# One addition of GpSimd put behind two products in each step of a state-space stage

## What was changed

In each GpSimd step but the first of a group, `add_square(n - 1, 0)` moves from ahead of the two products of the second half, `weigh(n, k, 2)` and `weigh(n, k, 3)`, to behind them, where `add_square(n - 1, 1)` already stands. Semaphores and their counts stay as they are.

```diff
                 if not first:
                     gate_half(g, j - 1, 1 - k, 1)
                 decayed_inputs(n, k)
-                if not first:
-                    add_square(n - 1, 0)
                 weigh(n, k, 2)
                 weigh(n, k, 3)
                 if not first:
+                    add_square(n - 1, 0)
                     add_square(n - 1, 1)
                 gate_half(g, j, k, 0)
```

## The program it belongs to

```python
proj = jnp.einsum('bsd,ed->bse', x, in_proj_w)         # gate 8192, hs+B+C 10240, dt 128
hBC  = silu(conv1d(hBC, conv_w, K=4) + conv_b)         # depthwise, causal
Y_diag = jnp.einsum('bzlhn,bzshn,bhzls,bzshp->bzlhp', Cc, Bc, L, xch)
Y_off  = jnp.einsum('bzlhn,bzhpn,bhzl->bzlhp', Cc, prev, jnp.exp(A_cum))
Y = (Y_diag + Y_off).reshape(b, s, H, P) + hs * D[None, None, :, None]
g = y * jax.nn.silu(gate)
gg = g.reshape(b, s, G, INTER // G)                    # G = 8 groups of 1024 channels
var = jnp.mean(gg * gg, axis=-1, keepdims=True)
out = (gg * jax.lax.rsqrt(var + EPS)).reshape(b, s, INTER) * norm_w
return jnp.einsum('bsi,oi->bso', out, out_proj_w)
```

## Baseline

| | |
|---|---|
| time, median of 3 runs | 2545.55 us (2542.51 to 2549.62) |
| profiled execution: its own time, its span | 2549.62 us, 2548.1 us |
| busy of the span: PE, VectorE, ScalarE, GpSimd | 95%, 66%, 56%, 50% |
| L2121, running sum of squares, 128 instructions | 163.5 us, 1277 ns each |
| L2103, products g_t, 256 instructions | 367.3 us, 1456 ns each |
| PE busy in the stretches of 165 us from 1305 to 2130 us | 163.75 or 163.76 us each |
| GpSimd and VectorE busy in the same stretches | 91.66 to 95.11 us, 117.56 to 122.29 us |
| PE waiting for g_t, from 1140 to 2470 us | 7.4 us, 2 times |
| PE waiting for the sum of squares, same stretch | 5.5 us, once |
| VectorE waiting for the sum of squares (L1912) | 17.2 us, 8 times, longest 7.2 us |
| VectorE waiting for ScalarE's first tap (L1884) | 145.7 us, 62 times |

### Its profile

One profiled execution on the slowest core, in us unless ns is written; L12 is line 12 of the kernel. 1 busy time (PEld: TensorE's weight loads), 2 busy tenths in 40 slices (PEclk: granted clock), 3 DMA queues, 4 the chain that ended last, 5 costly groups with the idle time before them and its releaser, 6 DMA issues. The chain is left out here.

```text
span 2548.1 us, 50024 instructions
## 1 busy us (share of the span) xinstructions
PE 2409.7 (95%) x14783; PEld 1220.0 (48%) x14783; DVE 1670.4 (66%) x2278; ACT 1431.3 (56%) x2074; POOL 1286.4 (50%) x1258
## 2 busy tenths in 40 slices
PE   5799999999999996889999999999999999999979
PEld 2244444444444442445555455555555555554544
DVE  4365565566656564677667678577677676776856
ACT  3355555555555552277557377376475574673742
POOL 2245545555555552138348167175383481671751
PEclk7899999999999997999999999999999999999979
DMA  4678888888888885045336155154153351451620
GB/s 113 206 210 245 233 239 245 242 233 236 248 240 232 241 232 155 1 123 147 73 89 147 37 123 132 33 140 107 52 146 74 88 146 45 117 139 29 142 54 34
DMA packets 398198, 367.31 MB, mean 144 GB/s; under 512 B 248930, under 2 KB 284338, under 8 KB 398146
## 3 DMA queue, kind: packets, MB, share of 16 engines
q1 hardware_dynamic: 365474, 252.87, 40.2%
q0 software_dynamic: 32672, 113.79, 13.7%
HBM read 178.86 MB, written 81.79 MB: 102 GB/s over the span
## 5 line engine op out<-in xcount | busy, mean ns | idle before, releaser
L1519 PE MATMUL bank<-xT_hi,w_pair 128*128 128x512 f16 x2048 | 630.7, 379 | 2.0 <-DVE conv L1884 2.0
L2103 POOL TENSOR_TENSOR g_t<-acum_slot,cb_diag 128x512 f32<-128x512 f32 x256 | 367.3, 1456 | 372.5 <-ACT acum_slot L1726 372.5
L948 ACT ACTIVATE probs<-bank 128x512 f32<-128x512 f32 x512 | 304.9, 597 | 355.5 <-PE bank L866 350.8
L1884 DVE SCALAR_TENSOR_TENSOR conv<-bank,chan,conv 128x510 f32<-128x510 f32 (+2 forms) x480 | 351.0, 745 | 177.3 <-ACT conv L1697 150.5
L1519 PE MATMUL bank<-xT_lo,w_pair 128*128 128x512 f16 x1024 | 388.1, 379 | 0.0
L1000 DVE TENSOR_REDUCE neg_max<-bank 128x2 f32<-128x512 f32 x512 | 324.1, 685 | 92.6 <-PE bank L846 92.3
L1519 PEld LDWEIGHTS bank<-xT_hi,w_pair 128*128 128x128 f16 x2048 | 201.0, 98 | 238.4 <-issue 9.4
L1657 PE MATMUL bank<-wout,gated_h 128*128 128x512 f16 x1024 | 306.7, 381 | 3.2 <-DVE gated_l L2081 2.5
L986 DVE SCALAR_TENSOR_TENSOR q_l<-bank,q_h 128x512 f16<-128x512 f32 x128 | 87.7, 686 | 196.8 <-ACT q_h L921 196.6
L864 PE MATMUL bank<-q_a,key_a 128*128 128x512 f16 x512 | 196.3, 383 | 10.9 <-issue 7.0
L833 PE MATMUL bank<-xT_hi,rope_h 128*128 128x512 f16 x512 | 195.0, 381 | 11.0 <-DVE rope_l L978 9.1
(11 more groups left out here) (214 smaller groups left out, 4230.7 us busy)
## 6 DMA issues: line engine op xcount, KB each, us to landing
acum_slot<-acum_rows SPq DMA_DIRECT2D x128, 512.0 KB, 4.2
pair_raw<-_L_attn_b_in_proj_w_dram POOLq DMA_DIRECT2D x64, 512.0 KB, 5.8
pair_cut<-w_pair POOLq DMA_DIRECT2D x64, 512.0 KB, 3.6
rope_raw<-in_L_attn_a_Wq_rope_dram SPq DMA_DIRECT2D x64, 256.0 KB, 5.4
out_raw<-L_attn_b_out_proj_w_dram POOLq DMA_DIRECT2D x64, 256.0 KB, 6.6
q_b<-q_h SPq DMA_DIRECT2D x128, 128.0 KB, 2.3
q_a<-q_h SPq DMA_DIRECT2D x128, 128.0 KB, 2.4
q_a<-q_l SPq DMA_DIRECT2D x128, 128.0 KB, 2.6
```

What stands on the lines that cost most here:

```text
L948: nc.scalar.activation(probs[u][:, :, :].rearrange("p e q -> p (e q)"), st_bank[u % 2][:, :], ACT.Exp, scale=EXP_SCALE).then_inc(exp_done, 1)
L1519: last = nc.tensor.matmul(proj_bank(r, z, h)[:, :], x, w_, start=i == 0, stop=i == len(passes) - 1)
L1884: nc.vector.scalar_tensor_tensor(acc[:, :, back:], src[:, :, 0:256 - back], chan[:, ds(t0, 1), 3 - back], acc[:, :, back:], ALU.mult, ALU. ...
L2103: nc.gpsimd.tensor_tensor(g_t[u][:, :], acum_k[k][:, e, h * HALF:(h + 1) * HALF], cb_diag[:, 4 * h:4 * h + 4, :].rearrange("p t l -> p (t ...
```

## A guess before measuring

The prediction took TensorE to set the pace in the state-space stage, busy 163.75 us in most stretches of 165. It summed added costs of 1 + 2 + 0.8 to about 3.5 us and forecast 2549 us, range 2543 to 2558.

## Timing with the edit

Slower: a run takes 1.0% more time than it did.

| | before | after |
|---|---|---|
| time, median | 2547.59 us (2542.51 to 2550.13) | 2573.21 us (2570.17 to 2576.22) |
| ratio, 95% interval | | 1.010 (1.008 to 1.012) |
| profiled execution: its own time, its span | 2549.62 us, 2548.1 us | 2578.36 us, 2576.8 us |
| g_t (L2103), mean | 1456 ns | 1460 ns |
| sum of squares (L2121), mean | 1277 ns | 1535 ns |

A forecast was written before the change was run, and what follows sets the result against it.

The forecast's parts named there:

- a margin missed by a few tenths of a microsecond in every regular step: State-space stage: the 0.1 us left before TensorE's second outputs block is missed in every regular step; slower, chance 0.22.
- this very chain: Regular steps: the later addition frees y later, skip waits for it, and the second outputs block needs skip's bank read.
- 0.1 us of room: Regular steps: skip would end at 1551.58 and the second outputs block start at 1551.68, leaving 0.1 us.
- the failed step: Regular steps, second outputs block: 0.02 us allowed in each of 49 steps for the later skip, 1 us.
- the program's last step: No projections cover the wait there; skip runs to 2458.2 and the outputs block starts about 0.8 us after 2457.52.
- the idle time for the shift: VectorE in regular steps: its shift of 1.3 us fits in the 2.33 us it idles for ScalarE afterwards.
- 1, 2 and 0.8 us: Forecast costs: 1 us over 49 regular steps, 2 us at most in seven tails, 0.8 us in the program's last step.
- The saving: g_t's products ready about 1.25 us earlier in 56 of 64 steps; claimed to help no regular step.
- The tails: Ends of groups: VectorE reaches the tail's skip about 0.3 us after 1582.96; seven tails give 2 us at most.
- The strongest rival named: VectorE and GpSimd meet less, g_t's pair loses its extra microsecond, about 2544 us; faster was given 0.07.

## Afterwards

### Why the prediction was wrong

**What it forecast.** 2549 us, no measurable change (range 2543 to 2558), with a chance of 0.22 for slower, for a margin missed by a few tenths of a microsecond in every regular step. Measured were 2573.21 us against 2547.59 us, a ratio of 1.010 (1.008 to 1.012). The margin was missed in just that way, but the range did not hold even that: 0.28 us in each of 48 steps are 13 us, which puts the 2545.55 us of then at some 2559 us.

**The main cause.** In each step GpSimd adds the squares of the pair before into a running sum and so frees the buffer y of the first half; only then may VectorE write y again (the skip term), and as VectorE reads the shared bank b_y in doing so, only then may TensorE start its second block of outputs. Put behind two products of g_t, the addition ends too late for this chain in 48 regular steps, and TensorE, busy for 163.8 of 165 us before, stops there for 0.52 us on average. The distance from the first to the second outputs block grew from 352.3 to 378.0 us in all, 25.7 us, the whole loss. With a second buffer for y, and all else as in the changed kernel, the time was 2545.2 us, 0.9994 (0.9984 to 1.0004) of before. With the addition put behind only one of the two products it was 2548.01 us, 1.0003 (0.9992 to 1.0014): the first 1.25 us of lateness are free.

**The path was right, its margin was not.** The prediction named this very chain and left it 0.1 us of room in a regular step. It took 0.1 us for the hand-over from the addition's end to skip and 0.73 us for skip, and counted nothing for the hand-over from skip to TensorE: 0.83 us in all, with 0.1 us of room behind it. In the looped groups of the changed kernel the outputs block starts 1.19 to 1.22 us after the addition's end, of which skip takes 0.75 us; the two hand-overs are 0.46 us together. The chain is 0.38 us longer than counted, and 0.1 us of room becomes a loss of 0.28 us: by the prediction's own times the addition would end 4.65 us after the first outputs block, and 4.65 + 1.21 = 5.86 us, against 5.58 us before. The first affected step of an inner group measures 5.88 or 5.89 us. This is the failed step: a term was put at 0.02 us a step that begins at 0.3 us. (It was also counted in 49 steps; the regular ones are 48, as the program's last step had its own term.)

**Where the 0.1 us came from.** In the trace before, skip waited for the sum of squares eight times, in seven tails and in the program's last step, and each time started 0.10 or 0.11 us after the addition's end. The figure was right there and did not hold in the steps of the loop that lost time, where the same hand-over took 0.22 to 0.24 us and the one from skip to TensorE 0.22 or 0.23 us. The last group of the changed kernel, which is written out behind the loop, shows what the shorter hand-overs are worth: 0.10 and 0.05 us, 0.90 us for the chain, and its first affected step lost 0.06 us instead of 0.30 us. The trace before had a sign of it: the gating on GpSimd started 0.40 or 0.41 us after VectorE's add (L1927) in six steps of each looped group and 0.20 us after it in the last group.

**It treated each step as if it started afresh.** The rest of the loss comes from what a late skip does to the next steps. VectorE runs its stream in order, so a later skip moves the differences of the next pair's first half (L1906) onto GpSimd's first pair of g_t. The prediction had checked that VectorE has the idle time for the shift (2.33 us, and it had), but not what the shifted instruction would run beside. Before, only GpSimd's second pair was held; after, the first pair takes up to 3.58 us instead of 2.50 as well. This is a second lost microsecond in the one chain that had become critical. With the first half's differences cut to a quarter, and the output wrong for it, the kernel took 2554.65 us: without that collision 18.6 us of the loss are gone. With both halves' differences cut it took 2546.89 us, as before, in the changed order. That the addition sits behind the products is thus harmless where GpSimd is not held up.

**Why the steps alternate.** In an inner group the first two affected steps lose 0.30 and 0.47 us, with a first pair of g_t of 2.50 and 3.00 us, and then the stalls come in pairs, 0.90 and 0.36 us, 0.97 and 0.33 us. ScalarE starts a step's exponentials right behind its last gate activation (L1714), which waits for a projection of TensorE (L1519), and that lies ahead of the stall: in the trace before 0.77 us ahead of the second outputs block, after a stall of 1 us some 1.75 us ahead. From the gate activation the chain in the changed kernel is 4.93 us to GpSimd's first pair, 10.44 us to the addition's end and 1.21 us to the outputs block, 16.58 us. A step that was late thus gives GpSimd a head start for the next. Two steps then take 14.48 - 0.77 + 16.58 = 30.29 us instead of 28.96 us, 1.33 us more; measured are 0.97 + 0.33 = 1.30 us. Without the first collision the chain is about 1 us shorter, which gives some 0.3 us for two steps, and 0.30 us was measured.

**The other terms.** The forecast's 1, 2 and 0.8 us add up to 3.8 us, not 3.5. The saving was forecast as nil, and no step of the loop became shorter for g_t ready earlier. The tails were given up to 2 us and cost nothing (69.68 us each, 69.69 before): VectorE reached the tail's skip just as its wait would have ended. The program's last step was given 0.8 us and its second block moved by 0.78 us; 0.2 us came back in the step ahead of it. The strongest rival named, that VectorE and GpSimd meet less and about 2544 us come of it, went the opposite way: they met more, the differences growing from 1311 to 1554 ns and the additions from 1277 to 1535 ns.

**What the collisions are.** When one of the differences and one of GpSimd's elementwise instructions overlap, whichever began later stretches by nearly the rest of the other (within 0.15 us in the rows here): in the changed kernel the addition that begins at 1577.31 takes 2.24 us instead of 1.27, and the differences from 1576.10 take 2.33 us instead of 1.22. The Trainium skill, in "SBUF — State Buffer" (section "SBUF: two separate sides"), has VectorE instructions with two inputs in SBUF and GpSimd's instructions share a port pair that one of them holds for a whole instruction while the other is blocked. The trace agrees: skip, which takes one of its inputs from the bank, took 0.75 us beside GpSimd's additions as it did alone, and the differences, with both inputs in SBUF, doubled.

**What stays open.** Why the hand-over from the addition to skip takes 0.22 to 0.24 us in the steps of the looped groups, but 0.11 us in their tails and 0.10 us in the last group, no run here shows. In the last group the stalls are about 0.21 us and do not alternate; its first pair of g_t takes 2.85 to 2.94 us in four steps of it, not 3.5 us. No run tried what sets that. The working for the alternation fits its two sums, but no run changed the start of the exponentials.

### What to carry to other kernels

When a producer is moved later on an engine that is half idle, follow its buffer to the pacing engine and count every hand-over on the way, the last one to the pacing engine too, at what the trace shows between instructions that wait in the same place of the program. Here it was 0.23 us each in the steps of the loop, where a tail and the written-out group showed 0.10 or 0.11 us. A margin of a tenth is then no margin, and each step of the loop may pay for it. Then move the consumer as well, with everything behind it in its in-order stream, and look at what the moved instructions will run beside: idle time on the engine is not enough. Where such a reader must come late, a second buffer for the tile that it frees takes it off the path: here 2 KB of each partition gave back the 28 us (2573.21 to 2545.2 us), though nothing beyond the time of the kernel before.

### What the runs showed of the hardware

- VectorE's differences and GpSimd's products and additions, each elementwise with two inputs in SBUF, hardly overlap: 1.22 us becomes up to 2.33 us, or 1.27 us up to 2.26 us, depending on which began first. With the later addition, and nothing else changed, the busy time of the differences grew by 31 us and that of the additions by 33 us.
- A dependence over three engines (GpSimd, VectorE, TensorE) with one 0.75 us instruction in its middle took 1.19 to 1.22 us from the end of the first to the start of the last in the steps of the looped groups, and 0.90 or 0.91 us in the group written out behind the loop.
- A stall in a pipeline whose parts start from different points of TensorE's stream need not repeat evenly: 0.30 us and 0 us in turn with one collision, 0.97 and 0.33 us with two.
